# One 32-bit product in place of three split ones, for the first linear map of the normalised two-layer stage

### Which function is being tuned?

```python
def _L2_gnn_ref(features, A, W1, b1, g1, be1, W2, b2, g2, be2):
    ...
    A_hat = A_norm * dinv[:, None] * dinv[None, :]
    agg = jnp.einsum('nm,bmd->bnd', A_hat, features)
    x = agg.reshape(-1, d)
    h = jax.nn.relu(_batchnorm(x @ W1.T + b1, g1, be1))
    out = h @ W2.T + b2
    out = _batchnorm(out, g2, be2)
    return out.reshape(b, n, -1)
...
    h = jnp.maximum(_layernorm(x, axis=-1), 0.0)
    x = x + _L1_gnn_ref(h, adj, ...)
    h = jnp.maximum(_layernorm(x, axis=-1), 0.0)
    x = x + _L2_gnn_ref(h, adj, ...)
```

### What was edited?

The aggregate leaves PSUM once, as a 32-bit copy by ScalarE (Bf); VectorE's subtraction for Bl goes. W1 is kept unsplit (w1_cols), and each half of the linear map is one full 32-bit matmul instead of three matmuls of split operands. TensorE's next step waits on ScalarE's copy where it waited on VectorE's subtraction. In the preparation ScalarE's copy and VectorE's subtraction for the two parts of W1 become one VectorE copy.

```diff
@@ tiles @@
-        Bh, Bl = carve(SR, 2048, 2, T), carve(SR, 3072, 2, T)
+        Bf = carve(SRF, 2048, 2, T)
...
@@ TensorE, l2_step @@
                     if st.from_(2, 2):
-                        pe.wait_ge(l2_agg_split, b - 1)
+                        pe.wait_ge(l2_agg_kept, b - 1)
...
                     b, r = st.b(3), st.ring(3, 2)
-                    pe.wait_ge(l2_agg_split, b + 1)
+                    pe.wait_ge(l2_agg_kept, b + 1)
                     if st.from_(3, 2):
                         pe.wait_ge(l2_zkept, b - 1)
                     for h in range(HALVES):
-                        mm = product(pe, bank[2 + 2 * r + h][:, :], (bn_wh[:, h, :], bn_wl[:, h, :]),
-                                     (Bh[:, r, :], Bl[:, r, :]))
+                        mm = pe.matmul(bank[2 + 2 * r + h][:, :], w1_cols[:, h, :], Bf[:, r, :], start=True, stop=True)
                     mm.then_inc(l2_z, 1)
...
@@ ScalarE, l2_step @@
-                    act.activation(Bh[:, r, :], bank[r][:, :], ACT.Copy).then_inc(l2_agg_hi, 1)
+                    act.activation(Bf[:, r, :], bank[r][:, :], ACT.Copy).then_inc(l2_agg_kept, 1)
...
@@ VectorE, preparation @@
                     elif kind == "bnw":
-                        split_lo(bn_wl[:, :, :].rearrange("p a b -> p (a b)"), bk[:, 0:HALVES * P],
-                                 bn_wh[:, :, :].rearrange("p a b -> p (a b)"))
+                        dve.tensor_copy(w1_cols[:, :, :].rearrange("p a b -> p (a b)"), bk[:, 0:HALVES * P])
...
@@ VectorE, l2_step @@
-                if st.has(2):
-                    b, r = st.b(2), st.ring(2, 2)
-                    dve.wait_ge(l2_agg_hi, b + 1)
-                    dve.tensor_tensor(Bl[:, r, :], bank[r][:, :], Bh[:, r, :].bitcast(F32),
-                                      ALU.subtract).then_inc(l2_agg_split, 1)
```

More of the change, by code:

```diff
@@ L108, in program @@
         gat_w = sb("gat_w", [P, P])
-        bn_wh = sb("bn_wh", [P, HALVES, P], F32R)
-        bn_wl = sb("bn_wl", [P, HALVES, P], F32R)
+        w1_cols = sb("w1_cols", [P, HALVES, P])
         w2_cols = sb("w2_cols", [P, HALVES, P])
@@ L346, in program @@
         l2_hi, l2_split = sem("l2_h_hi"), sem("l2_h_split")
-        l2_agg, l2_agg_hi, l2_agg_split = sem("l2_agg"), sem("l2_agg_hi"), sem("l2_agg_split")
+        l2_agg, l2_agg_kept = sem("l2_agg"), sem("l2_agg_kept")
         l2_z, l2_zkept, l2_zstats = sem("l2_z"), sem("l2_z_kept"), sem("l2_z_stats")
@@ L830, in prepare @@
                     bk = bank[BANKS[g]][:, :]
-                    if kind in ("adj", "bnw", "wih", "whh"):
+                    if kind in ("adj", "wih", "whh"):
                         act.wait_ge(prep_mm, g + 1)
@@ L834, in prepare @@
                         i = act.activation(Ath[:, c, :], bk, ACT.Copy)
-                    elif kind == "bnw":
-                        i = act.activation(bn_wh[:, :, :].rearrange("p a b -> p (a b)"), bk[:, 0:HALVES * P], ACT.Copy)
                     elif kind == "wih":
@@ L1104, in prepare @@
                     bk = bank[BANKS[g]][:, :]
-                    if kind not in ("adj", "bnw", "wih", "whh"):
+                    if kind not in ("adj", "wih", "whh"):
                         dve.wait_ge(prep_mm, g + 1)
```

### What does the profiler show before the change?

The page is one execution under the profiler, slowest core; times in us unless marked ns, Lnnn a source line. Parts: engine busy times, 40 slices in busy tenths (PEclk is TensorE's granted clock), DMA queues, the critical chain, the costliest instruction groups (busy, mean ns, idle before and its releaser), DMA issues.

```text
span 846.1 us, 12218 instructions
## 1 busy us (share of the span) xinstructions
PE 760.5 (90%) x3726; PEld 585.6 (69%) x3726; DVE 643.5 (76%) x1664; ACT 580.1 (69%) x1209; POOL 242.0 (29%) x737
## 2 busy tenths in 40 slices
PE   6999998989999999999479999998896948999986
PEld 5788887767889998878346666566663326777774
DVE  5888775787878887786979999867774646878773
ACT  4555554997676666665389999975664837777772
POOL 5544420000000000010655555255770023232310
PEclk9999999999999999999779999999997978999999
DMA  8500000000000000000000000001000000111111
GB/s 244 130 1 1 1 1 1 0 1 1 0 1 1 1 1 1 1 0 1 0 1 1 2 2 1 1 2 50 0 2 0 0 1 1 34 31 34 30 36 40
DMA packets 21466, 13.90 MB, mean 16 GB/s; under 512 B 749, under 2 KB 19866, under 8 KB 21402
## 3 DMA queue, kind: packets, MB, share of 16 engines
q1 hardware_dynamic: 21402, 13.13, 5.5%
HBM read 8.94 MB, written 4.19 MB: 16 GB/s over the span
## 4 chain that ended last, share of the span: by engine, by line
PE 66%; ACT 12%; DVE 12%; issue 6%; POOL 3%; DMA 0%; DVEq 0%; ACTq 0%; POOLq 0%
PE bank L296 11%; PE bank L691 11%; PE bank L298 10%; PE bank L297 10%; ACT scratch_f L896 5%; PE bank L773 4%; PE bank L517 4%; PE bank L659 3%; PE bank L663 3%; PE bank L660 3%; PE bank L709 3%; PE bank L697 2%; DVE scratch_f L1261 2%; ACT scratch_f L289 2%; PE bank L733 2%
## 5 line engine op out<-in xcount | busy, mean ns | idle before, releaser
L896 ACT ACTIVATE scratch_f<-bank,lstm_bias 128x512 f32<-128x512 f32 (+1 forms) x252 | 145.1, 638 | 23.5 <-PE bank L663 16.2
L289 ACT ACTIVATE scratch_f<-x_stream,ln_bias,ln_rstd 128x128 f32<-128x128 f32 x256 | 104.8, 482 | 44.9 <-POOL ln_bias L281 44.7
L487 POOL TENSOR_TENSOR scratch_f<-col_hi,col_lo 128x512 f32<-128x512 f32 x16 | 34.8, 2172 | 321.8 <-DVE col_lo L1277 252.3
L691 PE MATMUL bank<-scratch_f 128*128 128x512 f32 (+3 forms) x256 | 95.8, 517 | 4.2 <-DVE scratch_f L1310 4.2
L296 PE MATMUL bank<-col_hi,scratch_r 128*128 128x512 f32 (+1 forms) x252 | 93.4, 371 | 4.6 <-ACT scratch_f L896 3.1
L297 PE MATMUL bank<-col_lo,scratch_r 128*128 128x512 f32 (+1 forms) x252 | 92.9, 369 | 0.0
L298 PE MATMUL bank<-col_hi,scratch_r 128*128 128x512 f32 (+1 forms) x252 | 92.8, 368 | 0.0
L296 PE MATMUL bank<-adjT_hi,scratch_r 128*128 128x512 f32 x192 | 79.6, 414 | 9.2 <-DVE scratch_r L1414 6.1
L947 ACT ACTIVATE scratch_f<-scratch_f,soft_bias 128x512 f32<-128x512 f32 (+3 forms) x128 | 80.6, 632 | 0.0
L517 PE MATMUL bank<-ident,scratch_f 128*128 128x128 f32 x304 | 50.7, 295 | 31.1 <-ACT scratch_f L1056 15.9
L691 PEld LDWEIGHTS bank<-scratch_f 128*128 128x128 f32 x256 | 46.2, 190 | 43.9 <-issue 37.4
(11 more groups left out here) (192 smaller groups left out, 1911.1 us busy)
## 6 DMA issues: line engine op xcount, KB each, us to landing
x_stream<-in_x SPq DMA_DIRECT2D x16, 256.0 KB, 5.2
out_x<-x_stream SPq DMA_DIRECT2D x16, 256.0 KB, 2.3
adj_rows<-in_adj SPq DMA_DIRECT2D x2, 1024.0 KB, 5.4
scratch_f<-in_L_gnn_Whh SPq DMA_DIRECT2D x1, 768.0 KB, 10.2
scratch_f<-in_L_gnn_W SPq DMA_DIRECT2D x2, 128.0 KB, 2.4
scratch_f<-in_L_gnn_Wqkv SPq DMA_DIRECT2D x1, 192.0 KB, 2.8
scratch_f<-in_L_gnn_Wg SPq DMA_DIRECT2D x2, 64.0 KB, 5.0
gat_w<-in_L_gnn_W SPq DMA_DIRECT2D x1, 64.0 KB, 2.0
```

The costliest lines, as they stand in the source:

```text
L289: i = act.activation(N[:, st.ring(lag, ring), c, :], X[:, bass.ds(b, 1), c, :].rearrange("p o d -> p (o d)"), ACT.Relu, bias=nbias[:, r, c ...
L691: mm = pe.matmul(bank[7][:, t0:T], N[:, r, c, :], PT[:, c, t0:T], start=(c == 0), stop=(c == CH - 1))
L896: i = act.activation(tile_view(TG[:, k, g, :], p), tile_view(bank[4 * k + g], p), ACT.Tanh, bias=lstm_bias[:, p - 1, g:g + 1], scale=1.0 i ...
```

### How fast was the old version?

| what | value |
| --- | --- |
| time, median of 3 runs | 848.95 us (848.19 to 850.17) |
| profiled execution: its time / its span | 847.78 us / 846.1 us |
| busy in the span: PE, DVE, ACT, POOL | 760.5, 643.5, 580.1, 242.0 us |
| stretch 594 to 642 us: busy PE, DVE, ACT, POOL | 43.66, 34.97, 30.30, 28.42 us |
| granted TensorE clock in that stretch | 1.00 |
| L1419 DVE (Bl) in 594 to 645 us, mean of one | 683 ns |
| L1002 ACT (Bh), same, mean of one | 581 ns |
| L1007 ACT (z_kept), same, mean of one | 595 ns |

### Faster or slower?

New time over old: 1.0028, so close to no change.

The changed kernel took 851.69 us as the median of 20 runs (850.27 to 853.71) beside 849.35 us for the kernel before (20 runs, 846.57 to 852.03): a ratio of 1.0028, interval 1.0018 to 1.0038. It is slower by 0.28%, 2.3 us; 851.2 us had been predicted.

What follows compares the result with a forecast made beforehand. It took a ring of latencies, no full engine, to pace the third layer. Ring samples (+1 to +2 us), early maps (1.0 us) and end (+0.4 us) were put together as about +2.3 us: 851.2 us, between 849.0 and 853.0.

Steps and rivals of the forecast that it cites:

- the ring that paces the third layer: Third layer: latencies, no full engine, set the pace, returning to batch statistics after two or three samples, 4.8 to 4.9 us each.
- another way: Third layer, two-sample way through GpSimd, ScalarE and VectorE's list: dropping Bl saves 0.34 us a sample, but only there.
- The price of the full 32-bit matmul: Linear map on TensorE: 0.43 us per 512-column record, four taking 1.72 us, against 1.39 us for six split matmuls.
- Early maps among the attention steps: Three linear maps among the attention steps, where TensorE itself is the chain: 1.0 us added in all.
- Some 13 samples of the ring: Third layer: some 13 samples at 0.08 to 0.15 us each add 1 to 2 us.
- The end: Last linear maps: the last starts right behind the one before, without waiting for Bl, but both are longer: +0.4 us.
- a third of 0.33 us: Three-sample way through TensorE's map and the z_kept copies: grows by 0.33 us, 0.11 us a sample.
- The prediction's other case: Two-sample way really paces the third layer: 13 x 0.3 us less, about 846.5 us; faster by over 0.2% had chance 0.10.
- TensorE's wait for VectorE's split: Third layer, step shown: most of TensorE's 0.80 us wait gets filled by the longer map, leaving TensorE just unsaturated.

### Why was the prediction right?

**The main cause.** The change is 2.3 us slower because the first linear map takes TensorE longer, 1.72 us a sample instead of 1.39 us, on the ring that paces the third layer: a chain of waits that comes back to the batch statistics three samples later. With the change a round of it takes 15.01 and 15.03 us; before, 14.66 and 14.77 us. The length alone was tested in a pair of kernels that keep the split matmuls and have no subtraction: without additional matmuls the round is 14.67 and 14.65 us, with about 0.35 us of TensorE time added to each sample 15.01 and 15.02 us. The stretch from the end of the attention to the aggregation for the batch norm went from 84.14 to 86.97 us by it; it is 84.66 us before and 86.81 us with the change. The time of the lengthened kernel, 851.06 us (ratio to the kernel before 1.0019, 1.0006 to 1.0032), agrees with that of the change but is too coarse to show it by itself.

**VectorE's subtraction was nearly free.** The prediction said that the 0.68 us saved lie on another way, one that comes back after two samples and isn't the slowest. Two runs show it from both sides. Left out of the kernel before, it changed the time by a ratio of 0.9992 (0.9977 to 1.0006) and the stretch by -0.52 us; put back as dead work beside the 32-bit product, it left the ratio at 1.0024 (1.0012 to 1.0037), where the change has 1.0028, and the stretch 0.08 us longer. So VectorE's 9.3 us less busy time over the span buys next to nothing.

**The price of the full 32-bit matmul.** It had been read from the attention layer's own 32-bit matmuls, 3.45 us for eight records, 0.43 us each. In the map the four records take 1.72 us on the chain, the same. The six split matmuls start 0.232 us apart, 1.39 us, so that one full product costs 0.86 us against 0.70 us for three split ones. "FP8 and Floating Point Precision" in the Trainium skill (section "TensorE Precision Notes") says that true FP32 goes through the array in four passes; the trace shows 0.86/0.232 = 3.7 starts of a split matmul for one, which is nearer four than three.

**The sum, term by term.** Early maps among the attention steps: 1.0 us predicted for three, about 0.6 us measured, since only two of the three showed on the chain (+0.3 us each). Some 13 samples of the ring: +1 to +2 us predicted from 0.08 to 0.15 us a sample; ten samples showed 1.13 us, 0.11 us each, and up to the last map but one only 0.02 us came on top. The end, where the last two maps stand behind each other: +0.4 us predicted, 0.38 us measured. Together 2.12 us at the start of the batch-norm aggregation, 2.3 us in the medians.

**What was luck.** The terms of the prediction, with 1.0 us for the early maps, add up to 2.4 to 3.4 us; its total of 2.3 us lies below them. That it meets the measured 2.3 us to a tenth is luck; the measured terms were each in their range or below it. Nor are the 0.11 us a sample only a third of 0.33 us: before, the chain spent six of the ten samples in three-sample rounds, which grew by 0.61 us in all (29.43 to 30.04 us), and four in the two-sample way, 9.45 and 9.58 us. With the change these four took 19.55 us, one three-sample round and one step on TensorE's own list, 0.52 us more.

**The ring itself.** That the round goes by the z_kept copies (ScalarE's copies of the map's two halves) was tested by shortening it there: with the first half's copy released by the first half's matmul, a round of three samples fell from 15.0 to 14.5 us and the stretch from the attention's end to the aggregation from 86.81 to 84.19 us; the time was 847.66 us (ratio 0.9980 to the kernel before, 0.9962 to 0.9998).

**What was off in size.** The prediction's other case, that the subtraction's way paces the layer and the time ends lower, was priced at about 0.3 us a sample, as if taking the subtraction away shortened its way by the whole 0.68 us for two samples. In the run without it the next way through two samples, by ScalarE's own list, took 9.40 us against 9.45 and 9.58 us before: at most 0.1 us a sample. And TensorE's wait for VectorE's split, 0.80 us in the step that was read, was to have most of it filled by the longer map; over the layer it wasn't: these waits fell from 5.9 to 3.8 us in all between 579 and 645 us, as these rows of the waits show (before, then after: engine and line, released by; us in total, times, longest).

```profile
PE bank L296 <- DVE scratch_r L1414: 5.9, 10, 1.0
```

```profile
PE bank L295 <- DVE scratch_r L1409: 3.8, 8, 0.7
```

### What carries over to other kernels?

Where no engine is full, find the rounds of waits that come back to the same instruction some samples later, and divide each by its samples: work taken off an engine counts only if it lies on the longest of them, and work added to one counts by its length divided by that number of samples. Fewer and plainer instructions are not shorter ones: one full 32-bit matmul of 512 columns took 0.86 us here, three split ones 0.70 us. A copy that waits for two halves but could start after the first puts both its parts on such a round; releasing it by halves took 0.5 us from each round of three samples.

### What did the runs show of the hardware that was not expected?

The TensorE clock's return differs between executions. These are stretches of the kernel before and of the changed one behind the batch norm (busy time and count of TensorE, its weight loads, VectorE, ScalarE and GpSimd, then the granted clock, DMA share and GB/s; a clock between 0.50 and 1.00 is a mean over the 5 us):

```profile
700.00:705.00 5.00, 4.79 (x21) 4.29 (x22) 3.15 (x12) 2.29 (x6) 1.64 (x9) 0.61 0.00 0
705.00:710.00 5.00, 3.31 (x22) 2.40 (x22) 3.81 (x15) 4.13 (x12) 1.57 (x6) 1.00 0.00 0
710.00:715.00 5.00, 4.23 (x28) 3.34 (x27) 4.14 (x12) 4.09 (x12) 2.41 (x9) 1.00 0.00 0
```

```profile
700.00:705.00 5.00, 3.61 (x17) 3.41 (x17) 2.80 (x10) 3.12 (x7) 0.66 (x5) 0.50 0.00 0
705.00:710.00 5.00, 3.61 (x15) 2.80 (x13) 2.72 (x7) 2.24 (x5) 2.15 (x8) 0.74 0.00 0
710.00:715.00 5.00, 4.82 (x22) 4.34 (x21) 3.82 (x14) 3.72 (x13) 2.74 (x11) 0.66 0.00 0
```

Both come out of a stretch, 690 to 700 us, in which TensorE was busy 2.76 and 3.81 us of 10 us, at 0.50. Before the change the clock is back at 1.00 (2.4 GHz) from 705 us on; in the profile after it rises, falls again and is at 1.00 only from 715 us on, which put the changed kernel 1.8 us further back (the same ScalarE operation stands on the chain 1.22 us later at 700.68 us and 3.03 us later at 716.06 us). In the second linear map it was the other way round: the chain's 64 records there took 31.67 us before and 30.73 us after. The change with the subtraction put back as dead work, which has the same rounds, was at 1.00 from 710 us on; the kernel with the split matmuls and no subtraction rose and fell as the change did (0.83 from 705 us, 0.66 from 710 us, 1.00 from 715 us). So the later return doesn't go with the change. "TensorE: Matmul & The Clock Gate" in the Trainium skill (section "What's actually happening") knows two levels, 1.2 and 2.4 GHz, and says that the moment of the change varies from run to run. These traces agree as far as one execution of each kernel can show it, by the 5 us between 710 and 715 us at 0.66 in one and at 1.00 in another.

The executions also differ ahead of the change's place. The last ScalarE copy of the attention's probabilities starts at 560.8 to 561.1 us in four of the six profiles, at 562.26 us in that of the split matmuls without the subtraction, and at 563.58 us in that of the change with the copies released by halves. In the first of the two the clock came back later: it was at 0.50 from 435 to 440 us, where the kernel before had 0.73, and eight full 32-bit records took 4.47 us there instead of 3.44 us. In the other a transfer of the adjacency stands on the chain for 7.43 us at the very start, and the first such eight records start at 22.77 us instead of 20.45 us in the change. A difference of 2 us between two single executions therefore says little about a change; the stretch between two marks around it says more.
